# Edge coefficients in PSUM in place of an SBUF table, made at the end of the step ahead

## The edit

The table `coef` for all steps is replaced by a place for one step in PSUM bank 2 (columns 128 to 255; `arena_coef` stays as a buffer of the preparation). `coefficients` writes there, and it is called after the last weighting of a step (`u` = 7) in place of after `u` = 2. A wait for that weighting stands ahead of it, and one for the coefficients ahead of the first group of a step. The bank's first columns serve the groups that need more than one window (`extra` > 0).

```diff
--- before.py
+++ after.py
@@ -110,7 +110,6 @@
 
         dst_rel, src_cols, wgt_cols = (in_arena(arena_cols, n, f32) for n in range(3))
         arena_coef = sb("arena_coef", [P, (STEPS + 1) * ST * NB], f32)
-        coef = arena_coef[:, :].rearrange("p (t b) -> p t b", b=NB)
 
         low_high = sb("low_high", [P, 3, 16], f32)
         low_high_t = sb("low_high_t", [BLK, 2, GB], f32)
@@ -248,6 +247,7 @@
         blk_banks = [(ps[:, 6, :], ps[:, 7, :]), (ps[:, 0, :], ps[:, 1, :])]
 
         early_ps = ps[0:H3W, 7, 0:HDST]
+        coef = ps[:, 2, ST * NB:2 * ST * NB].rearrange("p (t b) -> p t b", b=NB)
 
 
         s_pad = sem("s_pad")
@@ -928,7 +928,7 @@
             def coefficients(n_expr, tile0):
 
                 dve.wait_ge(coef_mm, n_expr)
-                dve.tensor_tensor(coef[:, bass.ds(tile0, ST), :],
+                dve.tensor_tensor(coef,
                                   ps[:, 5, 0:ST * NB].rearrange("p (t b) -> p t b", b=NB),
                                   wgt_cols[:, bass.ds(tile0, ST)].unsqueeze(2).to_broadcast([P, ST, NB]),
                                   ALU.mult).then_inc(coef_done, 1)
@@ -1079,7 +1079,9 @@
                         if k == 0:
                             window_keys(it, u)
                         rel = dst_rel[:, bass.ds(tile0, TPG)]
-                        cf = coef[:, bass.ds(tile0, TPG), :]
+                        cf = coef[:, u * TPG:(u + 1) * TPG, :]
+                        if k == 0 and u == 0:
+                            dve.wait_ge(coef_done, it + 1)
                         dve.tensor_tensor(hot[:, u % 2, :, :], iota_w, rel.unsqueeze(2).to_broadcast([P, TPG, WIN]),
                                           ALU.is_equal).then_inc(onehot_ready if k == 0 else wts_ready, 1)
                         with dve.If(extra > 0):
@@ -1114,7 +1116,8 @@
                             dve.wait_ge(onehot_ready, i + 1)
                             weigh(wts[:, u % 2, :, :, :], hot[:, u % 2, :, :], cf).then_inc(wts_ready, 1)
                             window_hots(it, u, 1)
-                        if k == 0 and u == 2:
+                        if k == 0 and u == U - 1:
+                            dve.wait_ge(wts_ready, i + 1)
                             coefficients(it + 2, (it + 1) * ST)
                         if k == 0 and u == 0:
                             dve.wait_ge(blk_summed, it + 1)
```

## The computation

```python
h = jnp.maximum(_layernorm(x, axis=-1), 0.0)                 # (6250, 64)
coeff = w_comp[etype]                                        # (E, 4)
msg_b = jnp.einsum('ei,bio->ebo', h[src], weight)
msg = jnp.einsum('ebo,eb->eo', msg_b, coeff) * edge_weight[:, None]
agg = jax.ops.segment_sum(msg, dst, num_segments=6250)
x = x + jax.nn.relu(agg + bias)
```

## The kernel as it stood

| engine | busy us | share of the span | instructions |
|---|---|---|---|
| ScalarE (ACT) | 1885.8 | 78% | 3221 |
| TensorE (PE) | 1713.5 | 71% | 16490 |
| GpSimd (POOL) | 1599.3 | 66% | 1598 |
| VectorE (DVE) | 1588.5 | 66% | 7261 |

### One profiled run, no edit

How to read it: one execution, slowest core, us unless ns; L and a number is a source line. 1 busy time by engine, 2 the same in 40 slices (tenths; PEclk the granted TensorE clock), 3 DMA queues, 4 the chain that set the end, 5 groups by cost and what they waited for, 6 DMA issues and landing times.

```text
span 2421.0 us, 65157 instructions
## 1 busy us (share of the span) xinstructions
PE 1713.5 (71%) x16490; PEld 1126.2 (47%) x16491; DVE 1588.5 (66%) x7261; ACT 1885.8 (78%) x3221; POOL 1599.3 (66%) x1598
## 2 busy tenths in 40 slices
PE   1377776776666777777776766766777766669999
PEld 1244444444444444444444444444454444447665
DVE  6677777677676767667676776777776777733200
ACT  3499998899988988889888898898989898841000
POOL 2777777777777777777777777777777777710000
PEclk8578766667676676666666676777666777679999
DMA  5322222222222222222222222222222222259284
GB/s 148 100 58 66 66 59 57 67 59 61 57 66 58 66 58 58 65 52 66 58 66 58 58 67 56 61 58 66 59 66 58 59 66 59 58 136 298 83 294 169
DMA packets 301458, 196.20 MB, mean 81 GB/s; under 512 B 182769, under 2 KB 247705, under 8 KB 300925
## 3 DMA queue, kind: packets, MB, share of 16 engines
q1 hardware_dynamic: 242679, 136.61, 19.8%
q0 software_dynamic: 50512, 52.28, 11.6%
q10 hardware_dynamic: 8000, 5.00, 0.7%
HBM read 145.31 MB, written 49.20 MB: 80 GB/s over the span
## 4 chain that ended last, share of the span: by engine, by line
POOL 51%; issue 20%; PE 18%; DMA 3%; ACT 3%; DVE 2%; POOLq 1%; SPq 1%; DVEq 1%; ACTq 0%
POOL rows L581 51%; PE ps L1448 8%; PE ps L1320 4%; ACT arena_win L705 2%; DMA rows<-table,idx 2%; PE ps L1337 2%; PE ps L1370 1%; PE ps L1458 1%; DVE arena_win L1046 1%; POOLq L579 1%; SPq L388 1%; PE ps L1481 1%; PE ps L1461 0%; DMA keys_dram<-arena_coef 0%; POOLq L577 0%
## 5 line engine op out<-in xcount | busy, mean ns | idle before, releaser
L581 POOL DMA_INDIRECT rows<-table,idx x1568 | 1581.2, 1008 | 483.4 <-issue 476.4
L702 ACT ACTIVATE edge_rows_f<-ps 128x392 fp8e4<-128x392 f32 x784 | 1476.4, 1883 | 236.8 <-PE ps L1320 234.9
L1320 PE MATMUL ps<-arena_win 128*128 128x392 bf16 x2352 | 748.6, 446 | 222.1 <-ACT arena_win L705 151.0
L1032 DVE TENSOR_SCALAR arena_win<-iota_l,keys 128x128 bf16<-128x128 f16 x2352 | 467.6, 271 | 344.2 <-PE ps L1320 339.2
L1046 DVE TENSOR_SCALAR arena_win<-iota_q,key_rel 128x392 bf16<-128x392 f16 x2352 | 671.3, 329 | 0.0
L705 ACT ACTIVATE arena_win<-ps,neg_exact 128x392 bf16<-128x392 f32 x784 | 646.9, 825 | 0.0
L1337 PE MATMUL ps<-wts,rows 128*64 128x48 f32 x6272 | 360.9, 275 | 311.2 <-DMA rows<-table,idx 277.3
L1337 PEld LDWEIGHTS ps<-wts,rows 128*64 128x64 f32 x6272 | 310.5, 186 | 514.8 <-issue 427.7
L1320 PEld LDWEIGHTS ps<-arena_win 128*128 128x128 bf16 x2352 | 209.7, 116 | 439.0 <-ACT arena_win L705 261.6
L1370 PEld LDWEIGHTS ps<-edge_rows_f,arena_rows 128*97 128x97 bf16 x4802 | 333.9, 159 | 29.5 <-issue 12.6
L1370 PE MATMUL ps<-edge_rows_f,arena_rows 128*97 128x64 fp8e4 x4802 | 328.9, 235 | 0.0
(11 more groups left out here) (175 smaller groups left out, 1108.3 us busy)
## 6 DMA issues: line engine op xcount, KB each, us to landing
a_dram<-edge_rows_f SPq DMA_DIRECT2D x101, 392.0 KB
types<-types_dram SPq DMA_DIRECT2D x204, 128.0 KB
rows<-table,idx POOLq DMA_INDIRECT x1568
keys<-keys_dram SPq DMA_DIRECT2D x784, 3.0 KB
arena_cols<-a_dram SPq DMA_DIRECT2D x4, 3136.0 KB, 10.3
acc<-a_dram SPq DMA_DIRECT2D x4, 3136.0 KB, 11.1
arena_coef<-a_dram SPq DMA_DIRECT2D x4, 3136.0 KB, 10.6
early_dram<-edge_rows_f SPq DMA_DIRECT2D x101, 28.0 KB
```

The source lines that it names most:

```text
L581: pool.indirect_dma_start(rows[:, u, t, :], None, tables[k], bass.IndirectOffsetOnAxis(ap=idx[:, u, t:t + 1].bitcast(u32), axis=0),).then_ ...
L702: act.activation(a_half[:, s // HW, :, (s % HW) * WD:(s % HW + 1) * WD].rearrange("p b d -> p d b"), win.rearrange("p (d b) -> p d b", b=N ...
L1032: dve.tensor_scalar(row_hot[:, j, v, :], iota_l[:, :], keys[:, 2 * u + j, v, 1:2], None, ALU.is_equal)
L1320: ins = pe.matmul(ps[:, 3 + j, 0:WCOL], row_hot[:, j, v, :], col_hot[:, j, v, :], start=v == 0, stop=v == WVIS - 1)
```

## Forecast, written ahead of the run

GpSimd's gathers were taken to bound the loop; 74 us of their 107 us stretch would go, three quarters (55 us) showing as ScalarE limits next, giving 2365 us, 8 times in 10 between 2335 and 2405 us.

## On the chip

Run time went down by 1.4%.

The changed kernel takes 2387.57 us (median of four runs, 2378.32 to 2391.10) against 2417.23 us for the kernel before (median of four, 2410.41 to 2424.96): a ratio of 0.986, 95% interval 0.9821 to 0.990. It is 1.4% faster, clear of the noise, and inside the range that was given. The profiled execution took 2391.1 us, its span is 2388.9 us against 2421.0 us, which is 32 us less.

A forecast was written before the change was run, and what follows sets the result against it.

The forecast's parts named there:

- GpSimd sets the pace: In the loop of 49 steps, GpSimd is the limit: gathers 51% and issue 20% of the chain; TensorE waits 277 us.
- VectorE's reads of PSUM cost nothing: In VectorE's weighting of the one-hots, reading PSUM costs nothing visible (0.28 us for 128 elements), so its work stays.
- 74 us of the gathers' 107 us of stretch would go: In GpSimd's 1568 gathers, about 107 us is disturbance; 74 us comes from the two-SBUF-input weighting and should go.
- The share of 1.95 of 2.8 us: In 31 us of timeline from 1000 us on, 1.95 of 2.8 us stretch lies on five gathers overlapping a weighting.
- the later place of the coefficients costs 0.1 us a step: On VectorE, the late coefficients add one short wait per step, estimated 0.1 us x 49, on an engine with slack.
- ScalarE becomes the next limit: In the loop, ScalarE limits next: busy about 38 of a step's 42 us, waiting 235 us for TensorE.
- three quarters of the gain in the gathers would show: Of the 74 us saved in gathers, three quarters, 55 us, shows in kernel time, as ScalarE limits next.
- The forecast of a 55 us gain: For the whole kernel, three quarters of the 74 us saved in gathers, leading to 2365 us.
- the first term: The 74 us of gather stretch expected to go once the weighting's second input lies in PSUM.

## Looking back

### Why the prediction was right, and where its terms were off

The main cause of the measured outcome: VectorE's multiplication of the one-hots by the coefficients no longer has both inputs in SBUF, and so no longer holds off the gathers that GpSimd starts beside it. GpSimd set the pace of the loop; its gathers were busy 1581 us before and are busy 1537 us after, and the kernel went from 2417.2 to 2387.6 us. That it is the place of the input is shown from both sides. With the late place of the coefficients kept and only their memory put back to SBUF, the gain was gone (ratio to the kernel before 0.999, 0.9959 to 1.0021). With the coefficients left as they were and the other input, the one-hots, put into PSUM, the gain was there (0.9838, 0.9782 to 0.9893). With PSUM used for the coefficients but the early place kept, the gain was there too (0.9857, 0.9802 to 0.9913). In the traces, the gathers that begin 0.04 to 0.12 us behind a multiplication took 1.28 to 1.31 us in both kernels with two SBUF inputs (the kernel before and the one with the late place in SBUF), and 0.94 to 0.95 us in all three with one. Gathers over 1.6 us, up to 2.28 us, number 34 and 20 in the former, and 0, 0 and 1 in the latter.

The Trainium skill, page "SBUF — State Buffer", section "SBUF: two separate sides", has this as a rule: VectorE and GpSimd share one pair of SBUF ports, and it is an exclusive lock, which VectorE takes for an instruction with two SBUF inputs (against a GpSimd operation that reads SBUF) or in a 2-port mode. By that rule any one input moved to PSUM suffices, and the runs agree: 0.986 with the coefficients there, 0.984 with the one-hots there, 0.999 with neither.

- That GpSimd sets the pace, with 277 us of TensorE's waits for rows behind it: right.
- That VectorE's reads of PSUM cost nothing: right, 542 ns against 547 ns.
- That 74 us of the gathers' 107 us of stretch would go: the right mechanism, too large a size; 44.6 us went. The share of 1.95 of 2.8 us was taken from all stretched gathers that overlap a multiplication. The share held over the loop (72 of 101 us), but not all of it was the multiplication's doing: 28 us beside it are still there, 19 us of them in 37 gathers of 1.46 to 1.48 us that meet three wide one-hots of line 1046 (VectorE makes them for the adjacency windows) and then the multiplication. What a gather suffered from the wide one-hots was booked on the multiplication that followed them.
- That the later place of the coefficients costs 0.1 us a step: too small by a factor of ten. With GpSimd taken off the path (three gathers in place of four) the kernel before took 2323 us and the changed one 2385 us, 1.3 us a step. Moving the place alone gave 2344 us, place and added waits with the coefficients in SBUF 2379 us, both on another chip, so the place and the waits both cost something and PSUM is not the cause. It was counted as work on an engine with slack, but it lies at the turn of a step, where TensorE, and behind it ScalarE, wait for VectorE. The time of the full kernel doesn't show it: with PSUM and the early place, in two slots used in turn, it took 2386.9 us on a chip where the kernel before took 2420.1 us (0.9857), because the shortened gathers themselves then set that pace, 41.3 us a step.
- That ScalarE becomes the next limit: only in part. GpSimd did leave the chain that ended last (51% before, 0% after), though its gathers still follow each other without a gap but their issue. The loop that remains is a round of TensorE, VectorE and ScalarE, in which ScalarE still waits 180 us for TensorE.
- That three quarters of the gain in the gathers would show: 32 us of 45 us did, 0.72, but the missing part is elsewhere, so this share came out right for another reason than the one given. In the profiled executions 4 us went between the last gather and the dense stage, and 8 us in the dense stage, which began at a lower granted clock (0.59 in its first 20 us, before 0.77). The forecast of a 55 us gain was thus too large by the first term, and the measured 30 us lies within its range. That the underrated cost of the late place didn't show is luck: it just about reaches the pace that the shortened gathers set anyway (41.0 and 41.3 us a step).

What stays open: what in the wide one-hots of line 1046 stretches a gather (48 us of the 57 us that remain lie on gathers that begin while one runs), why 37 gathers reach 1.47 us though the multiplication behind the one-hots has one SBUF input, how the 62 us divide exactly between place and waits, and how the waits' cost divides between the wait for the last multiplication and the one for the coefficients.

### What to carry to other kernels

Where GpSimd issues the gathers and sets the pace, look at what VectorE runs beside the longest of them. If it is an instruction with two SBUF inputs, move one of them to PSUM: here VectorE's own time stayed (547 and 542 ns), and the gathers got shorter. What depends on when the two engines meet is to be counted over the whole loop and by relative start, since one instruction's overlap also contains its neighbour's. Before a change that trades off two engines is judged, take away a part of the pacing engine's work in both versions: that showed a cost of 62 us that the plain comparison hid, and moving the coefficients back early showed that removing the cost would have brought nothing.

### What the runs showed of the hardware that was not expected

- What a multiplication with two SBUF inputs costs a gather goes by how long it still runs when the gather begins. With 0.46 to 0.50 us still to run, the gather took 1.28 to 1.31 us, 75 times of 75; with 0.23 to 0.26 us to run, 1.05 to 1.08 us, 33 times of 33; with under 0.05 us to run, 0.94 to 0.95 us, 22 times of 24. In these the stretch is about the rest of the multiplication less 0.13 us. One that begins 0.16 to 0.24 us after the gather's start costs nothing: 36 of 37 such gathers in the kernel before took 0.94 to 0.95 us.
- The three wide one-hots that begin 0.12 us ahead of a gather leave it at 1.01 to 1.02 us if the small addition into `acc` follows them (two gathers), and at 1.46 to 1.48 us if the multiplication with one input in PSUM follows (37 gathers of 38; one was 1.02 us).
- With three gathers, a one-line move of a 0.28 us instruction by five groups made the kernel 21 us longer by the times (2322.6 and 2344.0 us, on two chips) and 37 us by the ratios to the kernel before: 0.4 to 0.8 us a step, more than the instruction itself takes.
